# Three inner chunks instead of four in a quantised layer, and a query-key weight product made ahead of two attention layers

## The edit

The inner rows of the quantised layer are cut into chunks of 128, 128 and 96. Its packed gate and up weights are filled to 384 rows with ones, and the part of the third chunk that has no rows is set to zero for the maximum and the rounding. The third weight copy of the cosine layer becomes two. Query and key weights of heads 0 to 3 are multiplied with each other per head, in layer 2 for layer 3 and in layer 4 (self-attention) for layer 6, scaled, and written over the two weights; the wide layers then multiply the normed rows by this product. Fillers: 12 to 16 in layer 2, 6 to 4 in layer 4, and two less in each wide layer.

```diff
+INNER_ROWS = (P, P, 352 - 2 * P)
...
-    IC, NI = 88, 4
+    IC, NI = P, 3
...
-        dst, src = ((q.wgT, g.ps[:, 5, 0:IC * NI]), (q.wuT, g.ps[:, 6, 0:IC * NI]), (q.wdT[0:IC, :], g.ps[0:IC, 7, :]))[i]
-        nc.vector.tensor_copy(dst, src).then_inc(f["f0_wT_sb"].sem, 1)
+        dst, src = ((q.wgT, g.ps[:, 5, 0:IC * NI]), (q.wuT, g.ps[:, 6, 0:IC * NI]), (q.wdT[:, 0:2 * D], g.ps[:, 7, 0:2 * D]))[i]
+        copied = nc.vector.tensor_copy(dst, src)
+        if i == 2:
+            rows = slice(0, INNER_ROWS[2])
+            copied = nc.vector.tensor_copy(q.wdT[rows, 2 * D:3 * D], g.ps[rows, 7, 2 * D:3 * D])
+        copied.then_inc(f["f0_wT_sb"].sem, 1)
...
+        v.memset(hmax[odd, 2:3], 0.0)
+        v.memset(h[odd, 2, 0:S], 0.0)
         for c in range(NI):
+            n = INNER_ROWS[c]
             e.wait_ge(f["f0_silu"].sem, f["f0_silu"](c + 1))
             e.wait_ge(f["f0_gu"].sem, f["f0_gu"](2 * c + 2))
-            ln(v.scalar_tensor_tensor(out=h[:, c, :], in0=g.ps[0:IC, 4 + c, :], scalar=sux[:, c:c + 1], in1=sg[:, c, :], op0=ALU.mult, op1=ALU.mult))
-            i = v.tensor_reduce(hmax[:, c:c + 1], h[:, c, :], AX.X, ALU.max, apply_absolute_value=True)
+            ln(v.scalar_tensor_tensor(out=h[0:n, c, :], in0=g.ps[0:n, 4 + c, :], scalar=sux[0:n, c:c + 1], in1=sg[0:n, c, :], op0=ALU.mult, op1=ALU.mult))
+            i = v.tensor_reduce(hmax[0:n, c:c + 1], h[0:n, c, :], AX.X, ALU.max, apply_absolute_value=True)
...
+        M_act(e)
         g.s4["act_trig"](e)
...
+        M_pe(e)
         e.wait_ge(f["f0_silu"].sem, f["f0_silu"](2))
-        fill(g, 12, 0)
+        fill(g, 16, 0)
         gmh["pe"](e)
...
+def first_products(g, pack, banks, made, copied):
+    wqT, wkT = piece(g, pack, "wq")[:, 0:BLK], piece(g, pack, "wkT")
+    half = HB // 2 * DC
+    def pe(e):
+        e.wait_ge(g.w_in[pack].sem, 16)
+        for h in range(HB):
+            j, o = divmod(h, 2)
+            r = slice(64 * o, 64 * o + 64)
+            i = g.nc.tensor.matmul(g.ps[:, banks[o], DC * j:DC * j + DC], wqT[r, P * j:P * j + P], wkT[r, DC * j:DC * j + DC], start=True, stop=True)
+        i.then_inc(made.sem, 1)
+    def act(e):
+        e.wait_ge(made.sem, made(1))
+        g.nc.scalar.activation(wqT[:, 0:half], g.ps[:, banks[0], 0:half], ACT.Copy, scale=64 ** -0.5)
+        g.nc.scalar.activation(wkT[:, 0:half], g.ps[:, banks[1], 0:half], ACT.Copy, scale=64 ** -0.5).then_inc(copied.sem, 1)
...
-        q_rows(0, PART[0])
         q_high(0)
...
+            if i == 0:
+                e.wait_ge(g.first[pack].sem, g.first[pack](1))
+                for h in range(HB):
+                    j, o = divmod(h, 2)
+                    some = (wq if o == 0 else piece(g, pack, "wkT"))[:, DC * j:DC * j + DC]
+                    d = t.matmul(QK[0][:, j, o, :], some, g.xnT[:, 0:S], start=True, stop=True)
+                d.then_inc(f["x_qk0"].sem, 1)
+                return
...
-        queries(range(0, HB // 2)).then_inc(f["x_q0"].sem, 1)
-        fill(g, 2, 7)
         queries_to_keys(0)
...
+        M_pe(e)
+        fill(g, 4, 2)
-        fill(g, 6, 2)
         pe_T(e, f["b_P0"], 0)
         fill(g, 4, 2)
+        e.wait_ge(f["b_M_sb"].sem, f["b_M_sb"](1))
         pe_T(e, f["b_P1"], 1)
...
         exponentials(1)
+        M_act(e)
         turned(0)
```

More of the change, by code:

```diff
@@ L131 @@
     l0a=[("kw", 4 * D), ("qw", 4 * D), ("w", D), ("b", D), ("bias", D)],
-    l0f=[("wg", 4 * D), ("wu", 4 * D), ("wd", 352)],
+    l0f=[("wg", 3 * D), ("wu", 3 * D), ("wd", 352)],
     l1x=[("wq", 1024), ("wkT", 8 * DC), ("wv", 1024), ("wo", 1024)],
@@ L1211, in pe @@
         for c in range(NI):
-            m.transpose(g.ps[:, 5, IC * c:IC * c + IC], wg[:, c, :], g.ident[0:IC, 0:IC])
-            m.transpose(g.ps[:, 6, IC * c:IC * c + IC], wu[:, c, :], g.ident[0:IC, 0:IC])
-            i = m.transpose(g.ps[0:IC, 7, D * c:D * c + D], wd[:, IC * c:IC * c + IC], g.ident)
+            m.transpose(g.ps[:, 5, IC * c:IC * c + IC], wg[:, c, :], g.ident)
+            m.transpose(g.ps[:, 6, IC * c:IC * c + IC], wu[:, c, :], g.ident)
+            i = m.transpose(g.ps[0:INNER_ROWS[c], 7, D * c:D * c + D], wd[:, IC * c:IC * c + INNER_ROWS[c]], g.ident)
         i.then_inc(f["f0_wT"].sem, 1)
@@ L1239, in layer_l0_quant_ffn @@
     tmp = g.early()
-    IC, NI = 88, 4
+    IC, NI = P, 3
+    odd = slice(INNER_ROWS[2], P)
     W = g.ffn_w
@@ L1256, in layer_l0_quant_ffn @@
     f = steps(g, flags(g, x_done=1, f0_gu=2 * NI, f0_silu=NI), rows_ready="f0_xi", rows_T="f0_xiT f0_back", T_ready="f0_xiT_sb",
-              products="f0_y", dve_step="f0_scale f0_hi f0_yT")
+              products="f0_M f0_y", act_step="f0_M_sb", dve_step="f0_scale f0_hi f0_yT")
+    g.first = {}
+    M_pe, M_act = first_products(g, "l1x", (3, 7), f["f0_M"], f["f0_M_sb"])
     gmx = global_max(g, amax, P, one, 5)
@@ L1314, in act @@
             e.wait_ge(f["f0_gu"].sem, f["f0_gu"](2 * c + 1))
-            s.activation(sg[:, c, :], g.ps[0:IC, c, :], ACT.Silu, scale=sgx[:, c:c + 1]).then_inc(f["f0_silu"].sem, 1)
+            n = INNER_ROWS[c]
+            s.activation(sg[0:n, c, :], g.ps[0:n, c, :], ACT.Silu, scale=sgx[0:n, c:c + 1]).then_inc(f["f0_silu"].sem, 1)
+        M_act(e)
         g.s4["act_trig"](e)
@@ L1332, in pe @@
         for c in range(NI):
-            m.matmul(g.ps[0:IC, c, :], wgT[:, IC * c:IC * c + IC], xiT, start=True, stop=True).then_inc(f["f0_gu"].sem, 1)
-            m.matmul(g.ps[0:IC, 4 + c, :], wuT[:, IC * c:IC * c + IC], xiT, start=True, stop=True).then_inc(f["f0_gu"].sem, 1)
+            n = INNER_ROWS[c]
+            m.matmul(g.ps[0:n, c, :], wgT[:, IC * c:IC * c + n], xiT, start=True, stop=True).then_inc(f["f0_gu"].sem, 1)
+            m.matmul(g.ps[0:n, 4 + c, :], wuT[:, IC * c:IC * c + n], xiT, start=True, stop=True).then_inc(f["f0_gu"].sem, 1)
+        M_pe(e)
         e.wait_ge(f["f0_silu"].sem, f["f0_silu"](2))
-        fill(g, 12, 0)
+        fill(g, 16, 0)
         gmh["pe"](e)
@@ L1340, in pe @@
         for c in range(NI):
-            i = m.matmul(g.ps[:, 0, 0:S], wdT[0:IC, D * c:D * c + D], hi[:, c, :], start=c == 0, stop=c == NI - 1)
+            n = INNER_ROWS[c]
+            i = m.matmul(g.ps[:, 0, 0:S], wdT[0:n, D * c:D * c + D], hi[0:n, c, :], start=c == 0, stop=c == NI - 1)
         i.then_inc(f["f0_y"].sem, 1)
         fill(g, 2, 1)
+        e.wait_ge(f["f0_M_sb"].sem, f["f0_M_sb"](1))
         e.wait_ge(f["f0_yT"].sem, f["f0_yT"](1))
@@ L1375 @@
 NCG = len(CG)
+def first_products(g, pack, banks, made, copied):
[12 more added lines that the diff above has]
+        g.nc.scalar.activation(wkT[:, 0:half], g.ps[:, banks[1], 0:half], ACT.Copy, scale=64 ** -0.5).then_inc(copied.sem, 1)
+    g.first[pack] = copied
+    return pe, act
 def cross_attention(g, layer, pack, bias):
@@ L1406, in cross_attention @@
               x_pv=NG, x_O=NBLK, x_out=NBLK, x_oT=NBLK, x_y=NBLK, x_added=NBLK - 1, x_done=1)
-    f = steps(g, f, products="x_q0 x_qk0 x_q1 x_qk1 x_qk2 x_z", dve_step="x_bias", act_step="x_qT0 x_qT1")
+    f = steps(g, f, products="x_qk0 x_q1 x_qk1 x_qk2 x_z", dve_step="x_bias", act_step="x_qT1")
     S_ = [g.ps[:, 2 * i:2 * i + 2, :].rearrange("p a (c n) -> p (a c) n", n=BLK) for i in range(2)]
@@ L1581, in queries_to_keys @@
         def queries_to_keys(i):
-            done = f["x_qT%d" % min(i, 1)]
-            e.wait_ge(done.sem, done(1))
+            if i == 0:
[6 more added lines that the diff above has]
+                return
+            e.wait_ge(f["x_qT1"].sem, f["x_qT1"](1))
             if i == 1:
@@ L1762, in layer_l1_self @@
     ln1 = own_layernorm(g, twice=True)
-    f = steps(g, flags(g, x_done=1), products="b_q0 b_k0 b_q1 b_k1 b_s0 b_s1 b_v0 b_v1 b_o b_y", rows_T="b_PT0 b_PT1",
-              dve_step="b_kT0 b_kT1 b_shift0 b_shift1 b_P0 b_v0_sb b_P1 b_oT", act_step="b_qT0 b_qT1 b_exp0 b_exp1 b_PT_sb0 b_v1_sb b_PT_sb1")
+    f = steps(g, flags(g, x_done=1), products="b_q0 b_k0 b_q1 b_k1 b_s0 b_s1 b_v0 b_v1 b_M b_o b_y", rows_T="b_PT0 b_PT1",
+              dve_step="b_kT0 b_kT1 b_shift0 b_shift1 b_P0 b_v0_sb b_P1 b_oT", act_step="b_qT0 b_qT1 b_exp0 b_exp1 b_M_sb b_PT_sb0 b_v1_sb b_PT_sb1")
     sm, pT, pe_T = turned_weights(g, tmp, [f["b_PT0"], f["b_PT1"]], (5, 7))
+    M_pe, M_act = first_products(g, "l2x", (7, 3), f["b_M"], f["b_M_sb"])
     HALF = BANK // 2
@@ L2978, in by_rows, with full @@
         return tall(np.ascontiguousarray(m.reshape(c, p, -1).transpose(1, 0, 2)).reshape(p, -1))
+    def full(m):
+        return np.concatenate([m, np.ones((-m.shape[0] % P, m.shape[1]), f32)], axis=0)
     def pairs(v):
@@ L2985, in cross @@
     def cross(p, wq, wk, wv, wo):
-        return dict(wq=a[p + wq], wkT=by_rows(a[p + wk].T), wv=tall(a[p + wv]), wo=by_rows(a[p + wo]))
+        return dict(wq=np.concatenate([by_rows(a[p + wq].T[0:BLK]), a[p + wq][:, BLK:]], axis=1), wkT=by_rows(a[p + wk].T), wv=tall(a[p + wv]), wo=by_rows(a[p + wo]))
     x0, n0, f0, x3, m2 = "L0_xattn_", "L0_attn_", "L0_ffn_", "L3_xattn_", "L3_ffn_"
@@ L3000, in host_packs @@
```

(2 more changed lines are left out.)

## The program it belongs to

```python
def _L0_ffn_ref(x, clip_x, clip_down, w_gate, w_up, w_down):   # 352 inner rows
    xq = _act_fake_quant(x, clip_x[0])            # scale: one global max|x| / 127
    gate = jnp.einsum('bsh,ih->bsi', xq, _weight_fake_quant(w_gate))
    up = jnp.einsum('bsh,ih->bsi', xq, _weight_fake_quant(w_up))
    h = _act_fake_quant(jax.nn.silu(gate) * up, clip_down[0])   # again one global max
    return jnp.einsum('bsi,hi->bsh', h, _weight_fake_quant(w_down))

def _L1_xattn_ref(x, context, Wq, Wk, Wv, Wo, bo):  # 16 heads of 64, 1601 keys of 96; _L2_xattn_ref alike
    q, k, v = split_heads(x @ Wq, context @ Wk, context @ Wv)
    attn = jax.nn.softmax(jnp.einsum('bhid,bhjd->bhij', q, k) * 64 ** -0.5, axis=-1)
    return merge_heads(jnp.einsum('bhij,bhjd->bhid', attn, v)) @ Wo + bo
```

## Baseline

| | before |
|---|---|
| median of 3 runs (lowest, highest) | 438.71 us (437.32, 438.74) |
| profiled execution: its own time / span of its slowest core | 440.06 / 438.3 us |
| spans of the other cores | 431.9 to 435.3 us |
| busy: TensorE, VectorE, ScalarE, GpSimd | 89%, 65%, 44%, 51% |
| chain that ended last: TensorE, VectorE, ScalarE, DMA | 58%, 24%, 8%, 5% |
| granted TensorE clock, by core | 0.977 to 0.984 |
| layer 2: the 12 fillers after its products | 2.76 us |
| layer 2: three rounding steps of the hidden values (L1296 to L1298) | 0.35 + 0.29 + 0.29 us |
| cosine layer: the three weight copies L1220, one after the other | 1.54 us |

### Profiler output for the unedited kernel

The page is one execution under the profiler, slowest core; times in us unless marked ns, Lnnn a source line. Parts: engine busy times, 40 slices in busy tenths (PEclk is TensorE's granted clock), DMA queues, the critical chain, the costliest instruction groups (busy, mean ns, idle before and its releaser), DMA issues.

```text
span 438.3 us, 7698 instructions; the slowest of 8 cores (431.9 to 438.3 us)
## 1 busy us (share of the span) xinstructions
PE 390.7 (89%) x2908; PEld 274.2 (63%) x2908; DVE 285.9 (65%) x732; ACT 194.4 (44%) x401; POOL 222.4 (51%) x245
## 2 busy tenths in 40 slices
PE   3599899999889897999999999999999837998887
PEld 2278799998744543578886455688864313774444
DVE  2758999888868866555535523755345499936463
ACT  3543555542538734275561333465633343023531
POOL 5666787889590030044443989744432169922000
PEclk9979999999999998999999999999999986999999
DMA  6454974400000000999200000000004000054000
GB/s 165 154 148 130 265 230 172 136 3 0 1 0 1 0 2 0 335 311 334 113 1 1 2 1 0 1 1 1 0 1 158 0 0 1 0 193 192 1 1 4
DMA packets 5798, 33.59 MB, mean 77 GB/s; under 512 B 1233, under 2 KB 2050, under 8 KB 4994
## 3 DMA queue, kind: packets, MB, share of 16 engines
q1 hardware_dynamic: 5024, 32.98, 23.1%
q10 hardware_dynamic: 738, 0.13, 0.2%
HBM read 32.96 MB, written 0.03 MB: 75 GB/s over the span
## 4 chain that ended last, share of the span: by engine, by line
PE 58%; DVE 24%; ACT 8%; DMA 5%; issue 3%; ACTq 1%; SPq 0%; DVEq 0%
PE banks L244 6%; PE banks L878 5%; PE banks L810 4%; PE banks L851 4%; DVE room L2633 4%; DMA room<-in_ctx_rows 3%; DVE room L2628 3%; PE banks L1630 3%; PE banks L1646 2%; PE banks L1650 2%; PE banks L1647 2%; PE banks L1631 2%; PE banks L1632 2%; PE banks L1609 2%; DMA room<-room 2%
## 5 line engine op out<-in xcount | busy, mean ns | idle before, releaser
L244 PE MATMUL banks<-ctx_hi 128*128 128x512 bf16 x410 | 106.1, 390 | 10.4 <-DVE room L2633 9.9
L1445 POOL TENSOR_TENSOR room<-room 128x768 bf16<-128x768 f32 (+1 forms) x24 | 40.7, 1694 | 67.1 <-ACT room L1487 38.8
L244 PEld LDWEIGHTS banks<-ctx_hi 128*128 128x128 bf16 x410 | 39.6, 103 | 50.2 <-issue 14.9
L1510 DVE TENSOR_REDUCE room<-banks 128x1 f32<-128x512 f32 x64 | 34.8, 584 | 20.7 <-PE banks L1609 20.1
L1486 ACT ACTIVATE room<-banks 128x768 bf16<-128x768 f32 (+1 forms) x32 | 27.7, 865 | 27.9 <-PE banks L1632 26.5
L810 PE MATMUL banks<-room 97*128 97x128 f32 x208 | 29.5, 295 | 3.3 <-DMA room<-room 2.2
L810 PEld LDWEIGHTS banks<-room 97*128 97x128 f32 x208 | 27.6, 206 | 6.5 <-issue 3.6
L1630 PE MATMUL banks<-room,ctxT_hi 97*128 97x256 bf16 x104 | 28.5, 274 | 0.0
L1631 PE MATMUL banks<-room,ctxT_hi 96*128 96x256 bf16 x104 | 28.4, 273 | 0.0
L506 POOL TENSOR_TENSOR room<-room 128x1792 f32<-128x1792 f32 x7 | 23.5, 3357 | 9.4 <-ACT room L700 9.4
L1632 PE MATMUL banks<-room,ctxT_lo 96*128 96x256 bf16 x104 | 28.1, 270 | 0.0
(11 more groups left out here) (582 smaller groups left out, 891.2 us busy)
## 6 DMA issues: line engine op xcount, KB each, us to landing
room<-in_moe SPq DMA_DIRECT2D x1, 6144.0 KB, 28.9
room<-in_ctx_rows SPq DMA_DIRECT2D x9, 637.0 KB, 6.3
room<-in_ctx_T SPq DMA_DIRECT2D x8, 624.0 KB, 8.2
room<-in_moe SPq DMA_DIRECT2D x1, 4100.0 KB, 15.5
room<-in_l1s SPq DMA_DIRECT2D x1, 2048.0 KB, 9.8
room<-in_l1x SPq DMA_DIRECT2D x1, 1920.0 KB, 10.4
room<-in_l2x SPq DMA_DIRECT2D x1, 1920.0 KB, 34.5
room<-in_moe_b SPq DMA_DIRECT2D x1, 1024.0 KB, 6.5
```

The costliest lines, as they stand in the source:

```text
L244: g.nc.tensor.matmul(g.ps[:, bank, :], rows[:, 0:P], rows[:, 0:BANK], start=True, stop=True)
L1445: eng.tensor_tensor(pl[k % 3][:, 0:n, :], pf[k % 2][:, 0:n, :], ph[k % 3][:, 0:n, :], ALU.subtract).then_inc(sem, 1)
L1510: v.tensor_reduce(pm[:, u // 4, u % 4:u % 4 + 1], unit_bank(b, u)[:, 0:n], AX.X, ALU.max).then_inc(f["x_red"].sem, 1)
```

## Forecast, written ahead of the run

The kernel was taken as bound by a chain of twelve layers, with VectorE setting the pace in the quantised one. 1.5 (quantised) + 1.0 (wide) - 0.05 (weight copy) = 2.45 us, 438.7 to 436.2; range 434.8 to 437.8.

## On the chip

Faster: a run takes 1.0% less time than it did.

| | before | after |
|---|---|---|
| median of 4 runs (lowest, highest) | 438.73 us (437.32, 439.21) | 434.38 us (432.81, 434.95) |
| profiled execution: its own time / span of its slowest core | 440.06 / 438.3 us | 434.95 / 433.2 us |
| spans of the other cores | 431.9 to 435.3 us | 427.3 to 430.9 us |
| granted TensorE clock, by core | 0.977 to 0.984 | 0.979 to 0.988 |

The changed kernel is faster: 4.35 us by the medians, a ratio of 0.990 (95% interval 0.9865 to 0.9936). Here and in the experiments, executions in which half of the chip's cores ran at a lower clock and took some per cent longer are left out of every median and ratio.

A forecast was written before the change was run, and what follows sets the result against it.

The forecast's parts named there:

- Three chunks instead of four: Quantised layer: VectorE sets the pace with a multiply and a maximum per inner chunk; one chunk less takes away 1.37 us.
- The wait of 2.52 us for the maximum: Quantised layer: 1.15 us left; four fillers take 0.92, new product 0.84, less 0.43 for a gate-up pair; VectorE barely last.
- Rounding 192 instead of 256 columns: Quantised layer: rounding fewer columns gives perhaps 0.15 us of its 0.93.
- Each wide attention layer gains 0.5 us: Wide layers: copy and second product (0.94 us) disappear, eight full-height passes cost 0.45 more; net 0.5 each, 1.0 for both.
- The product made ahead: Self-attention layer: 0.84 us less two fillers (0.46) fits TensorE's 0.59 wait, copies fall into ScalarE's idle time: 0.
- The extra weight copy of the cosine layer: Cosine layer: one more weight copy costs some 0.05 us.
- The strongest way to a slower kernel: Weight product and copies don't fit, TensorE late at global maximum and softmax transposes, lower clock: 439.5 us; slower 0.05.

The follow-up runs named there:

- the chunks alone: Changed kernel without the query-key product, its copies and use; three chunks and 16 fillers stay, layer 4 has 6 fillers again: 435.11 us against 437.5, ratio 0.9947.

## Looking back

### Why the prediction was too small

**The main cause.** The kernel became 4.35 us faster (438.73 to 434.38) where 2.45 was forecast. The largest term that the forecast left out is TensorE's clock in the quantised layer, layer 2: it was put at nothing, and it gave 1.18 us. Before the change TensorE waited 2.52 us there for the maximum of the hidden values, and on every core its granted clock fell to 0.50 of full speed, at the latest 1.8 us behind the wait. The seven products that nobody reads, which stand behind the maximum, then took 2.98 us instead of 1.69 (one core, before and after), while VectorE has 1.5 us of work there to round; the down product stood in line behind them. With the wait gone the clock stays at 1.00. It was shown both ways: the kernel before with ten more unread products in the wait and nothing else changed took 1.18 us less in this layer (20.67 to 19.49) and less in all (435.85 us against 437.5, ratio 0.9974, 0.9954 to 0.9994), and the changed kernel with its wait put back by taking twelve away took 1.74 us more in the layer (18.19 to 19.93). The three chunks alone, with the clock held, account for another 1.36 us of the layer, and the query-key product made ahead for 0.70 and 0.72 in the two wide layers.

The Trainium skill, page "TensorE: Matmul & The Clock Gate", section "The HAM clock gate (the "warmup" mystery)", says that TensorE's clock is gated to 1.2 GHz when the engine is idle and goes to 2.4 GHz by how busy it has been. This trace agrees: the clock went from 1.00 to 0.50 behind a wait of 2.52 us and came back while TensorE worked, and with ten more unread products in the wait it stayed at 1.00.

**Point by point.**

- *Three chunks instead of four take away one step of VectorE, 1.37 us.* Right. Between the kernel before with its wait filled (19.49) and the chunks alone (18.13) lie 1.36 us.
- *The wait of 2.52 us for the maximum is taken up by the earlier maximum, four more unread products (fillers) and the product of query and key weights that is now made ahead, and VectorE still ends last, barely.* The added work came to 1.33 us against 1.15 left of the wait, and only a short wait for ScalarE, which was not given a size, was to make it fit. It came out as a tie: on one core the last filler ended at 162.50 and VectorE's maximum at 162.47, and with four fillers less the layer took the same 18.19 us. But this is the step at which the forecast failed. I read the wait as room for added work and put its effect on the clock behind it at nothing, although the granted clock of the whole kernel was 0.98 and not 1, and the trace of the kernel before had the seven unread products behind the wait in 2.3 to 3.2 us. That is 1.18 us that the sum lacked.
- *Rounding 192 instead of 256 columns of hidden values gives 0.15 us.* Wrong, it gave nothing: 0.35 + 0.29 + 0.29 us before, 0.41 + 0.26 + 0.26 after.
- *Each wide attention layer gains 0.5 us: a copy and a second product of 0.94 us go, and four added passes of TensorE over all 128 rows cost 0.45.* The mechanism was right, the size too small. The layers gained 0.70 and 0.72, and neither gained with the chunks alone. From the start of the first weight load to the ScalarE step behind the passes it was 0.70 with four passes and is 0.94 with eight: four passes more cost 0.24 us, 0.06 each. I had taken some 0.11 to 0.13 each from the weight loads of the four (0.52 us together); the eight loads, of 96 columns instead of 128, took 0.75.
- *The product made ahead costs nothing in the self-attention layer, where its copies fall into ScalarE's idle time.* Nearly: 0.07 us there, of which the next layer gave 0.06 back, and 0.06 in the quantised layer. It took 0.69 us, not 0.84.
- *The extra weight copy of the cosine layer costs 0.05 us.* It cost nothing: 1.46 us from the first copy to the step behind them, before and after.
- *The strongest way to a slower kernel: the added work doesn't fit, and the clock comes out lower in the reshaped waits.* The clock was thought of only as a loss. The reshaped wait of the quantised layer is shorter and the clock behind it is higher.
- *The sum, 2.45 us, and the range, 434.8 to 437.8.* The layers give 4.15: 1.18 more for the clock, 0.42 more in the wide layers, 0.26 in layer 7, 0.05 for the copy, less 0.15 for rounding and 0.06 for the product. The time lies below the range. Without the clock's 1.18 it would have been near 435.6, inside.

**Left open.** Layer 7, which no line of the change touches, became 0.26 us shorter, on all cores, and so it is with the chunks alone (11.46 us against 11.72) but not with more fillers alone (11.72). The step is ScalarE's first in the layer, behind VectorE's variance. Core 2, before and then after:

```profile
324.08 0.17 DVE L267 BATCH_NORM_AGGREGATE mv<-st 64x2 f32<-64x6 f32 x1
...
324.62 0.29 ACT L292 ACTIVATE sd<-mv,eps 64x1 f32<-64x1 f32 x1 [5.17 <-DVE mv L267]
```

```profile
320.27 0.17 DVE L267 BATCH_NORM_AGGREGATE mv<-st 64x2 f32<-64x6 f32 x1
...
320.54 0.29 ACT L292 ACTIVATE sd<-mv,eps 64x1 f32<-64x1 f32 x1 [4.89 <-DVE mv L267]
```

ScalarE began 0.37 us after the variance was there (324.62 less 324.25) and begins 0.10 after it now. In the other layers of this core it begins 0.10 after it, or less, in both kernels. ScalarE had nothing else to do in the 5 us before. What makes the difference, and which part of the chunks' edit shifts it, was not tried.

### What to carry to other kernels

Before pricing work that goes into a wait of TensorE, read the granted clock in windows behind that wait: if it falls there, closing the wait pays twice, once for the work and once in all that stands in TensorE's queue behind it. Unread products are a cheap probe: adding ten of them to one wait told 1.18 us of clock from 1.36 us of real work. And fillers between a result and the product that waits for it were harmless here only at full clock, where seven took 1.69 us beside 1.5 us of VectorE's work; at half clock they took 2.98. But taking five of them away handed the slow clock to the next layer, which cost 1.42 us there and took back more than the 0.68 gained.

### What the runs showed of the hardware

- After the wait of 2.52 us in layer 2 the clock fell on all eight cores; with that wait at 0.89, 0.37 and 0.24 us it fell on none. The length of a wait alone does not settle it: in the first layer of the kernel before, a wait of 2.55 us on core 6 was followed by 1.00, and one of 2.01 us on core 7 by 0.50.
- The point of the fall scattered: on core 1 the clock was at 0.50 over the whole first microsecond behind the wait, on core 0 it fell 1.8 us behind it. Layer 2 of the kernel before took 21.37 us on the first and 20.21 on the second, while the changed kernel takes 18.19 to 18.20 on every core.
- In the kernel before with two instead of seven unread products behind the maximum the clock was at 0.50 until 1.4 to 4.0 us into the next layer, by core. With seven it was back at 1.00 by 0.8 us into that layer on all eight.
- f32 products over 64 columns: four passes with 128 x 128 weights took 0.66 us, eight with 128 x 96 weights 0.89, so four passes more cost 0.06 each. Eight passes with 64 rows of weights took 0.56.
